# Expert results scattered home and combined in a last stage, or added to the output as they come, in a graph, attention and expert block on one core

## The chip, the cores and the metric

The kernel runs on one core of a Trainium2 chip. The metric is device time in microseconds (us) from one execution to the next result, lower is better. The core has a matrix engine (PE, with its weight loads shown as PEld), a vector engine (DVE), a scalar engine (ACT), GpSimd (POOL), and a sync engine (SP) that here only issues transfers. SP, ACT and POOL can all issue DMAs; in this program POOL issues the indirect ones, which read or write one row per entry of a list of 128 indices.

## What is computed

6250 nodes with 256 features pass through three graph attention layers and a linear attention, both added to the input, and then through an expert layer. Only this last layer is touched by the change. In the reference it reads:

```python
def _moe(tokens, router_w, w1, b1, w2, b2):
    logits = tokens.astype(jnp.float32) @ router_w.astype(jnp.float32).T
    probs = jax.nn.softmax(logits, axis=-1)
    rw, re = jax.lax.top_k(probs, TOP_K)                      # TOP_K = 2 of 8 experts
    rw = rw / jnp.maximum(rw.sum(-1, keepdims=True), 1e-12)
    combine = jnp.zeros((N, E), tokens.dtype).at[jnp.arange(N)[:, None], re].set(rw)
    out = tokens
    for e in range(E):
        h = jax.nn.gelu(tokens @ w1[e] + b1[e], approximate=False)
        y = h @ w2[e] + b2[e]
        out = out + combine[:, e:e + 1] * y
    return out

x = x + graph + attention
x = x + _moe(layernorm(x))
```

Each node thus gets its own row, its normalised row, and the results of two experts, each times a gate share.

## The kernel before

The program runs in blocks, one after the other; all engines meet between two blocks. Nearly all of the span goes to the graph layers (`edge_pass`, three times), which the change leaves alone but for the width of one row. `feed_forward` then runs three blocks.

**route** goes through the 49 tiles of 128 nodes in 8 chunks of 3, 7, ..., 7, 4 tiles. For a chunk SP loads the sum so far (`base_d` to `k_x`, L1515), DVE divides the graph sums and adds them (`average`, L1578 and L1581), and takes the statistics; ACT normalises into `k_tok` (L1738); `rest` (L1607) writes the part of the output that is known, the row plus its normalised row, to `acc`, in SBUF; PE computes the router's scores and DVE picks two experts and works out the two gate shares (L1652, to `f_share`) and a place for the row in each of the two experts' regions of `slots_d`. POOL scatters each row, with its node number and first expert, to both places (L1549, 2 x 49 indirect DMAs). SP also issues the loads of all expert weights here (L1519 to L1523), after the third chunk's load.

**experts** goes through 56 units of 256 rows (2 tiles of 128), all of one expert each. Per unit: SP loads the rows (`x_slots`, L1848), PE transposes them (L1860), multiplies by `w1` (L1870) and, after the gelu on ACT (L1913), by `w2` (L1881); DVE copies the unit's `w1` (L1945), works out where each row's result goes (`homes`, L1931 to L1938) and adds the bias while it reads PSUM into `x_y` (L1951); POOL scatters the results to `homes_d` (L1973, 2 x 56 indirect DMAs). `homes_d` has two rows for each node, one for the first expert and one for the second, and spare rows for the blanks that fill up a unit. So no two scatters write the same row. `x_y` and the index lists have four buffers; a unit's scatter must have landed before the unit four further on may write its index list. POOL waits for the unit's indices and results, and for no scatter until the block ends:

```python
need(pool, homed, n + 1)
need(pool, y_out, n + 1)
pool.sem_inc(T.passed, 1)
for t in range(TILES):
    pool.indirect_dma_start(T.homes_d, ..., y[:, u, t, :], None).then_inc(sent[u], 16)
```

**combine** is the last block. SP loads the two rows of every node back from `homes_d` (L2006, 14 loads in chunks of 7 tiles), DVE multiplies each by its share and adds it to `acc` (L2019, 98 instructions), and ACT stores `acc` to the output (L2029, L2034).

Of the kernel before, what the change touches and what calls it, by code (L numbers as in the profile page):

```python
# [4 lines left out]
F32 = mybir.dt.float32  # L5
# [7 lines left out]
P = 128  # L13
# [58 lines left out]
XROW = FEAT + 2  # L72
# [1338 lines left out]
def feed_forward(nc, T, router_t, w1, b1, w2, b2, out):  # L1411


    with ExitStack() as ctx:
        def sb(name, shape, dt=F32):
            return ctx.enter_context(nc.sbuf_tensor("f_" + name, shape, dt))

        T.share = sb("share", [P, NT, 2])
        T.units = sb("units", [1, 2, UNITS], I32)
        T.expert = sb("expert", [P, UNITS])  # L1420
        T.spare = sb("spare", [P, UNITS, UNIT // P])
# [6 lines left out]
        route(nc, T, router_t, w1, b1, w2, b2)  # L1428
        experts(nc, T)
        combine(nc, T, out)  # L1430


def route(nc, T, router_t, w1, b1, w2, b2):
# [3 lines left out]
    with ExitStack() as ctx:  # L1437
# [15 lines left out]
        wide = [P, G, EXPERTS]  # L1453

# [54 lines left out]
        with nc.Block() as block:  # L1509
            @block.sync  # L1510
            def _(sp):
                sp.dma_start(rt_sb[:, :, :], router_t.rearrange("(c p) n -> p c n", p=P)).then_inc(loaded, 16)
# [12 lines left out]
            @block.gpsimd  # L1525
            def _(pool):
# [10 lines left out]
                pool.iota(T.spare[:, :, :].rearrange("p k t -> p (k t)"), pattern=[[P, UNITS * UNIT // P]],  # L1537
                          base=2 * NODES_PAD, channel_multiplier=1, allow_small_or_imprecise_dtypes=True
                          ).then_inc(ready, 1)
# [17 lines left out]
            def _(dve):  # L1557
# [63 lines left out]
                def picks(n):  # L1621
# [29 lines left out]
                    for i in range(2):  # L1651
                        link(dve.tensor_tensor(T.share[:, FIRST[n]:FIRST[n + 1], i], top[i][:, 0:g], red_, ALU.mult))  # L1652
# [55 lines left out]
                dve.wait_ge(ready, 6 + 2 * len(resets))  # L1708
# [94 lines left out]
def experts(nc, T):  # L1803


    with ExitStack() as ctx:
        def sb(name, shape, dt=F32):
            return ctx.enter_context(nc.sbuf_tensor("x_" + name, shape, dt))
# [4 lines left out]
        def ps(name, width):  # L1813
# [9 lines left out]
        home = sb("home", [P, 2, TILES])  # L1823
        home_i = sb("home_i", [P, IN, TILES], I32)
        x_ps, h_ps, y_ps = ps("x_ps", FC * UNIT), ps("h_ps", FC * 512), ps("y_ps", FC * UNIT)
        turned, x_out, expanded, gelu, contracted, other, homed, y_out, w1_ready = map(sem, (
            "turned", "x_out", "expanded", "gelu", "contracted", "other", "homed", "y_out", "w1_ready"))
# [13 lines left out]
        with nc.Block() as block:  # L1841
# [11 lines left out]
            def _(pe):  # L1853
# [72 lines left out]
            def _(dve):  # L1926
                def homes(n, u):

                    need(dve, x_in[u], routed[u] + 16 * (uses(n, u, IN) + 1))
                    need(dve, homed, n - 1)  # L1930
                    dve.tensor_scalar(home[:, u % 2, :], slots[:, u, :, FEAT + 1], T.expert[:, bass.ds(n, 1)],  # L1931
                                      float(NODES_PAD), ALU.not_equal, ALU.mult).then_inc(other, 1)
                    need(dve, other, 2 * n + 1)
                    dve.tensor_tensor(home[:, u % 2, :], home[:, u % 2, :], slots[:, u, :, FEAT], ALU.add
                                      ).then_inc(other, 1)
                    need(dve, other, 2 * n + 2)
                    need(dve, sent[u], 16 * TILES * uses(n, u, IN))
                    dve.tensor_tensor(home_i[:, u, :].unsqueeze(1), home[:, u % 2, :].unsqueeze(1),  # L1938
                                      T.spare[:, bass.ds(n, 1), :], ALU.min).then_inc(homed, 1)
# [8 lines left out]
                def result(n, u):  # L1948
# [4 lines left out]
                                      ALU.add).then_inc(y_out, 1)  # L1953
# [25 lines left out]


def combine(nc, T, out):


    with ExitStack() as ctx:
        def sem(name):
            return ctx.enter_context(nc.semaphore("c_" + name))

        G = CHUNK_TILES
        CHUNKS = NT // G
        IN = 3  # L1990
        y = ctx.enter_context(nc.sbuf_tensor("c_y", [P, IN, 2, G, FEAT], F32))
        y_in = T.x_in[0:IN]
        base = [16 * slot_total(UNITS, u, len(T.x_in)) + 16 * slot_total(len(ROUTE_SIZES), u, 3) for u in range(IN)]
        half, added, stored = map(sem, ("half", "added", "stored"))

        def acc(t, tiles=1):
            return T.acc[:, t * ROW:(t + tiles) * ROW].rearrange("p (t r) -> p t r", r=ROW)[:, :, 0:FEAT]

        with nc.Block() as block:  # L1999
            @block.sync  # L2000
            def _(sp):
                for n in range(CHUNKS):
                    need(sp, added, G * (n - IN + 1))
                    for i in range(2):
                        at = i * NODES_PAD + n * G * P
                        sp.dma_start(y[:, n % IN, i, :, :], T.homes_d[at:at + G * P, :]  # L2006
                                     .rearrange("(t p) f -> p t f", p=P)).then_inc(y_in[n % IN], 16)

            @block.vector
            def _(dve):  # L2010
                for n in range(CHUNKS):
                    dve.wait_ge(y_in[n % IN], base[n % IN] + 32 * (n // IN + 1))
                    for i in range(2):
                        if i == 1:
                            dve.wait_ge(half, G * (n + 1))
                        for t in range(G):
                            k = n * G + t
                            to = T.acc[:, k * ROW:k * ROW + FEAT]
                            dve.scalar_tensor_tensor(to, y[:, n % IN, i, t, :], T.share[:, k, i:i + 1], to, ALU.mult,  # L2019
                                                     ALU.add).then_inc(added if i else half, 1)  # L2020

            @block.scalar
            def _(act):
                stores = 0
                for n in range(CHUNKS):
                    act.wait_ge(added, G * (n + 1))
                    full = min(NODES - n * G * P, G * P) // P
                    at = n * G * P
                    act.dma_start(out[at:at + full * P, :].rearrange("(t p) f -> p t f", p=P), acc(n * G, full)  # L2029
                                  ).then_inc(stored, 16)  # L2030
                    stores += 1
                    if full < G:
                        at += full * P
                        act.dma_start(out[at:NODES, :], T.acc[0:NODES - at, (n * G + full) * ROW:  # L2034
                                                              (n * G + full) * ROW + FEAT]).then_inc(stored, 16)
                        stores += 1
                act.wait_ge(stored, 16 * stores)
# [6 lines left out]
def program(nc, x, src_t, dst_groups, dst_last, W, al, ar, b, wkv_t, wq, wo_t, bout, router_t, w1, b1, w2, b2,  # L2044
# [9 lines left out]
    T.homes_d = nc.dram_tensor("homes_d", (2 * NODES_PAD + UNITS * UNIT, FEAT), F32, kind="Internal").ap()  # L2054
# [74 lines left out]
```

## Time and profile before

| | |
|---|---|
| median of 3 runs | 6964.34 us (6961.81 to 6970.6) |
| the profiled execution | 6962.18 us, of which the span of its instructions is 6960.5 us |
| busy, share of the span | PE 70%, DVE 71%, ACT 51%, POOL 70% |
| route, from its first instruction to its last scatter's issue | 6467.3 to 6647.5 us |
| experts, first scatter's start to last scatter's end on POOL | 6672.9 to 6887.4 us |
| combine, first load's issue to the end | 6898.6 to 6960.5 us |

Times in a view count from the span's start. A row of the timeline gives start, duration, engine, line, operation, `out<-in` and, in brackets, the idle time before it and who ended it. Names starting with `k_` belong to route, `x_` to experts, `f_` to both, `c_` to combine. An indirect DMA's time on POOL is that of writing its list of addresses; when its data lands is told by the view of DMA issues. Register, branch and semaphore instructions have no row; they show as idle time.

### The profile page before, as it was taken

How to read it: one execution, taken by the hardware profiler on the slowest of the kernel's cores; microseconds unless marked ns; L12 is line 12 of the kernel's file. 1: busy time of each engine (PE TensorE's matmuls, PEld its weight loads, DVE VectorE, ACT ScalarE, POOL GpSimd, SP SyncE). 2: the span in 40 equal slices, each digit the busy share in tenths (PEclk: the TensorE clock that was granted, in tenths of full speed). 3: DMA queues.
4: the chain of work that ended last, by engine and by line, in shares of the span. 5: the costliest groups of instructions: out<-in, count | busy, mean ns of one | idle time of the engine just before them, and what ended most of it. 6: DMA issues, size and time to landing. Idle time of an engine off the chain costs nothing. (4 is left out here: it accounts for less than half of the span.)

```text
span 6960.5 us, 125793 instructions
## 1 busy us (share of the span) xinstructions
PE 4890.4 (70%) x22528; PEld 3539.8 (51%) x22529; DVE 4967.2 (71%) x11921; ACT 3582.6 (51%) x9083; POOL 4872.3 (70%) x5109
## 2 busy tenths in 40 slices
PE   5777777777766677777777766677766777666475
PEld 3555555555545455555555545455545555444464
DVE  6777777777776677777777777667776776777734
ACT  4555556555544555555555554444444444444422
POOL 3777777777773777777777775677777777777542
PEclk8878777777788787878778788888878787887587
DMA  7555555555553555555555554555555555554335
GB/s 212 159 157 161 158 158 159 159 159 158 156 157 112 159 159 160 160 154 160 155 160 159 157 156 115 153 151 150 150 149 152 148 153 151 149 146 138 125 117 185
DMA packets 613032, 1068.08 MB, mean 153 GB/s; under 512 B 201770, under 2 KB 402710, under 8 KB 612634
## 3 DMA queue, kind: packets, MB, share of 16 engines
q0 software_dynamic: 246464, 697.34, 36.6%
q1 hardware_dynamic: 315306, 320.19, 14.8%
q10 hardware_dynamic: 50992, 48.10, 2.1%
q14 instruction: 241, 1.97, 0.1%
q8 instruction: 29, 0.48, 0.0%
HBM read 935.93 MB, written 129.10 MB: 153 GB/s over the span
## 5 line engine op out<-in xcount | busy, mean ns | idle before, releaser
L603 POOL DMA_INDIRECT g_rows<-rows_d,idx x4848 | 4603.4, 950 | 1558.9 <-issue 1440.2
L1110 PE MATMUL sum_ps<-weighted,hot 128*128 128x264 f32 x10848 | 3577.6, 478 | 6.7 <-DVE weighted L827 3.6
L1110 PEld LDWEIGHTS sum_ps<-weighted,hot 128*128 128x128 f32 x10848 | 2395.1, 236 | 484.3 <-issue 88.6
L959 ACT ACTIVATE square<-row,neg_loc 128x128 f32<-128x128 f32 x5424 | 1722.2, 388 | 152.1 <-ACT hot L962 25.3
L827 DVE TENSOR_TENSOR weighted<-g_rows,ex_ps 128x1024 f32<-128x1024 f32 x1356 | 1620.5, 1216 | 168.6 <-ACT ex_ps L975 168.6
L1073 PE MATMUL turn_ps<-ident,e 128*128 128x128 f32 x339 | 132.9, 392 | 1504.7 <-DVE e L761 1504.7
L962 ACT ACTIVATE hot<-square,one 128x512 f32<-128x512 f32 x1356 | 978.9, 722 | 151.4 <-ACT square L959 1.4
L968 ACT ACTIVATE resc<-ex_ps 128x8 f32<-128x8 f32 x339 | 60.1, 177 | 1662.4 <-PE ex_ps L1093 1662.4
L1073 PEld LDWEIGHTS turn_ps<-ident,e 128*128 128x128 f32 x339 | 55.0, 162 | 1680.2 <-issue 994.4
L845 DVE TENSOR_TENSOR acc<-acc,sum_ps 128x264 f32 x1356 | 575.8, 425 | 330.3 <-issue 281.8
L755 DVE TENSOR_TENSOR pre<-g_rows,er_ps 128x32 f32<-128x32 f32 x1356 | 207.7, 206 | 546.3 <-POOLq L587 307.2
L975 ACT ACTIVATE ex_ps<-below_m 128x128 f32<-128x128 f32 x339 | 95.3, 281 | 798.6 <-DVE below_m L818 798.6
L737 DVE TENSOR_SCALAR hot_t<-loc_row,col 128x2176 bf16<-128x2176 bf16 x339 | 449.8, 1327 | 0.0
L1064 PEld LDWEIGHTS er_ps<-er,hot_t 128*128 128x128 bf16 x5424 | 199.9, 100 | 112.2 <-issue 75.3
L767 DVE TENSOR_TENSOR_SCAN er_ps<-flags,turn_ps 128x128 f32<-128x128 f32 x339 | 146.0, 431 | 138.1 <-PE turn_ps L1073 138.1
L1064 PE MATMUL er_ps<-er,hot_t 128*128 x5424 | 195.0, 176 | 51.0 <-DVE hot_t L737 50.5
L818 DVE TENSOR_TENSOR below_m<-e,turn_ps 128x128 f32<-128x128 f32 x339 | 97.4, 287 | 175.6 <-PE turn_ps L1099 174.6
L1099 PE MATMUL turn_ps<-ident,bwd 128*128 128x128 f32 x339 | 120.7, 356 | 127.0 <-DVE bwd L812 126.9
L1973 POOL DMA_INDIRECT homes_d<-x_y,x_home_i x112 | 108.6, 969 | 131.3 <-issue 105.7
L743 DVE TENSOR_REDUCE er_ps<-er_ps 128x128 f32<-128x384 f32 x339 | 189.4, 559 | 2.9 <-PE er_ps L1064 2.9
L835 DVE TENSOR_TENSOR acc<-acc,resc 128x264 f32 x339 | 147.6, 435 | 56.4 <-DVE acc L845 25.8
L1030 PE MATMUL kv_ps<-wkv,m_xt 128*128 128x512 f32 x392 | 187.2, 600 | 0.0
(272 smaller groups left out, 5401.5 us busy)
## 6 DMA issues: line engine op xcount, KB each, us to landing
loc_row<-loc_d SPq DMA_DIRECT2D x339, 512.0 KB
g_rows<-rows_d,idx POOLq DMA_INDIRECT x4848
slots_d<-blank SPq DMA_DIRECT2D x226, 258.0 KB
flags<-flag_d SPq DMA_DIRECT2D x2712, 8.1 KB
m_xt<-xt_d ACTq DMA_DIRECT2D x147, 128.0 KB
x_slots<-slots_d SPq DMA_DIRECT2D x56, 258.0 KB, 2.8
rows_d<-g_rows SPq DMA_DIRECT2D x14, 924.0 KB, 4.2
c_y<-homes_d SPq DMA_DIRECT2D x14, 896.0 KB, 11.5
```

The source lines that it names most:

```text
L603: pool.indirect_dma_start(S.rows[:, at, :], None, T.rows_d[l], bass.IndirectOffsetOnAxis(ap=T.idx[:, u, k * LOT + j:k * LOT + j + 1].bitca ...
L737: dve.tensor_scalar(S.hot_t[:, :, 0:P], S.loc_row[:, u, :], T.col[:, 0:1], None, ALU.is_equal).then_inc(S.hot_t_ready, 1)
L743: dve.tensor_reduce(S.fwd.rearrange("p (t h) -> p t h", h=HEADS).unsqueeze(3), S.er_ps[:, 0:GT * 3 * HEADS].rearrange("p (t k h) -> p t h ...
L755: dve.tensor_tensor(S.pre[:, one].rearrange("p (t h) -> p t h", h=HEADS), el[:, :, :, HD], S.fwd[:, one].rearrange("p (t h) -> p t h", h=H ...
L827: dve.tensor_tensor(out[:, :, 0:HD], raw[:, :, 0:HD], S.ex[:, v * m:(v + 1) * m].unsqueeze(2).to_broadcast([P, m, HD]), ALU.mult).then_inc ...
L845: dve.tensor_tensor(w, w, S.sum_ps[v % SUMS][:, 0:ROW], ALU.add).then_inc(S.added, 1)
L959: nc.scalar.activation(S.square[:, j, :], T.row[:, :], ACT.Square, bias=at).then_inc(S.squared, 1)
L962: nc.scalar.activation(S.hot[:, u, 4 * q:4 * q + 4, :], S.square[:, :, :], ACT.Relu, scale=-1.0, bias=T.one[:, 0:1]).then_inc(S.squares_re ...
L1030: t = nc.tensor.matmul(S.kv_ps[:, :], S.xt[:, c * P:(c + 1) * P], S.wkv[:, c, :], start=(c == 0), stop=(c == FC - 1))
L1064: i = nc.tensor.matmul(S.er_ps[:, t * 3 * HEADS:(t + 1) * 3 * HEADS], S.hot_t[:, t, 0:P], T.er3_flat[:, bass.ds(d[t // BT] * 3 * HEADS, 3 ...
L1073: nc.tensor.transpose(S.e_t, S.e[:, :], T.ident[:, :]).then_inc(S.e_t_ready, 1)
L1110: i = nc.tensor.matmul(S.sum_ps[v % SUMS][:, 0:ROW], S.hot[:, u, t, :], S.weighted[:, u, t, :], start=(t % BT == 0), stop=(t % BT == BT - 1))
```

## The change

Route now stores the known part to the output itself, chunk by chunk; a row carries both gate shares along to the expert's region (`XROW` grows from 258 to 260 numbers); experts multiplies a result by its share and adds it to the output in DRAM by an accumulating scatter. Two units of different experts can hold the same node, and so a unit's scatters wait until those of the unit before have landed. A blank's index lies beyond the last node and its row is left out by the bound. The spare rows, `homes_d` and the block combine are gone.

```diff
-XROW = FEAT + 2
+XROW = FEAT + 4
...
         with nc.Block() as block:                       # route
             @block.sync
             def _(sp):
+                def store(n):
+                    sp.wait_ge(based, n + 1)
+                    full = min(NODES - FIRST[n] * P, SIZES[n] * P) // P
+                    at = FIRST[n] * P
+                    sp.dma_start(out[at:at + full * P, :].rearrange("(t p) f -> p t f", p=P), acc(FIRST[n], full)
+                                 ).then_inc(T.out_stored, 16)
...
                 for n in range(CHUNKS):
                     need(sp, based, n - IN + 1)
                     sp.dma_start(xin[:, n % IN, 0:SIZES[n], :], T.base_d[FIRST[n] * P:FIRST[n + 1] * P, :]
                                  .rearrange("(t p) f -> p t f", p=P)).then_inc(x_in[n % IN], 16)
+                    if n >= IN - 1:
+                        store(n - IN + 1)
                     if n == 2:
                         for to, w in ((T.w1_sb, w1), (T.w2_sb, w2)):
...
+                for n in range(CHUNKS - IN + 1, CHUNKS):
+                    store(n)
...
-                        link(dve.tensor_tensor(T.share[:, FIRST[n]:FIRST[n + 1], i], top[i][:, 0:g], red_, ALU.mult))
+                        link(dve.tensor_tensor(tok[:, u, 0:g, FEAT + 2 + i], top[i][:, 0:g], red_, ALU.mult), wait=i == 1)
...
                 def contract(n, u):                     # experts, PE
-                    need(pe, y_out, n - 1)
+                    need(pe, y_read, n - 1)
...
                 def homes(n, u):                        # experts, DVE
...
+                    expert = slots[:, u, :, FEAT + 1]
+                    need(dve, y_out, n - 1)
+                    for i, op in enumerate((ALU.is_equal, ALU.not_equal)):
+                        dve.scalar_tensor_tensor(part[:, u % 2, i, :], expert, T.expert[:, bass.ds(n, 1)],
+                                                 slots[:, u, :, FEAT + 2 + i], op, ALU.mult).then_inc(other, 1)
                     need(dve, sent[u], 16 * TILES * uses(n, u, IN))
+                    dve.tensor_copy(home_i[:, u, :], slots[:, u, :, FEAT]).then_inc(other, 1)
+                    need(dve, other, 3 * n + 2)
+                    dve.tensor_tensor(share[:, u % 2, :], part[:, u % 2, 0, :], part[:, u % 2, 1, :], ALU.add
+                                      ).then_inc(homed, 1)
...
                 def result(n, u):
...
                     dve.tensor_tensor(y[:, u, :, :], y_ps[u % 2][:, :].rearrange("p (t f) -> p t f", f=FEAT),
                                       b2_flat[:, bass.ds(e * FEAT, FEAT)].unsqueeze(1).to_broadcast([P, TILES, FEAT]),
-                                      ALU.add).then_inc(y_out, 1)
+                                      ALU.add).then_inc(y_read, 1)
+                    need(dve, y_read, n + 1)
+                    need(dve, homed, n + 1)
+                    dve.tensor_tensor(y[:, u, :, :], y[:, u, :, :],
+                                      share[:, u % 2, :].unsqueeze(2).to_broadcast([P, TILES, FEAT]), ALU.mult
+                                      ).then_inc(y_out, 1)
...
                 def step(n, u):                         # experts, POOL
-                    need(pool, homed, n + 1)
+                    need(pool, other, 3 * n + 3)
                     need(pool, y_out, n + 1)
+                    before = (u - 1) % IN
+                    if not isinstance(n, int) or n > 0:
+                        need(pool, sent[before], 16 * TILES * (uses(n, u, IN) + (1 if u else 0)))
                     pool.sem_inc(T.passed, 1)
                     for t in range(TILES):
                         pool.indirect_dma_start(
-                            T.homes_d, bass.IndirectOffsetOnAxis(ap=home_i[:, u, t:t + 1].bitcast(U32), axis=0),
-                            y[:, u, t, :], None).then_inc(sent[u], 16)
+                            out, bass.IndirectOffsetOnAxis(ap=home_i[:, u, t:t + 1].bitcast(U32), axis=0),
+                            y[:, u, t, :], None, bounds_check=NODES - 1, oob_is_err=False,
+                            compute_op=ALU.add).then_inc(sent[u], 16)
+                pool.wait_ge(T.out_stored, 16 * T.out_stores)
                 steps(pool, UNITS, IN, step)
...
-def combine(nc, T, out):
```

On POOL, at the start of the loop of experts, the first of the four units in a round ( `x_homed` and `x_other` tell of the indices, `x_y_out` of the results, `sent` of a landed scatter), before:

```order
L89 UNCONDITIONAL_BRANCH
L89 ISA
L1973 DMA homes_d<-x_y,x_home_i 26880x256 [waits x_homed,x_y_out]
L1973 DMA homes_d<-x_y,x_home_i 26880x256
L81 REGISTER_ALU
```

and after the change:

```order
L89 UNCONDITIONAL_BRANCH
L89 ISA
L81 REGISTER_ALU [waits x_other]
L81 ISA [waits x_y_out]
L1999 DMA out<-x_y,x_home_i 6250x256 [waits sent3]
L1999 DMA out<-x_y,x_home_i 6250x256
```

The first of a unit's two scatters now also waits for the unit before, through its `sent`; the second still follows the first at once.

On SP, in route (`k_based` tells that a chunk's known part is in `acc`), before:

```order
L1515 DMA k_x<-base_d 128x7x256 x2
L1519 DMA f_w<-in_w 128x16x256 x2
L1520 DMA f_b<-in_b 128x2048
L1523 DMA f_b<-in_b 128x16x1
L1515 DMA k_x<-base_d 128x7x256 [waits k_based] x4
L1515 DMA k_x<-base_d 128x4x256 [waits k_based]
```

and after:

```order
L1531 DMA k_x<-base_d 128x7x256 x2
L1519 DMA out<-acc 128x3x256 [waits k_based]
L1537 DMA f_w<-in_w 128x16x256 x2
L1538 DMA f_b<-in_b 128x2048
L1541 DMA f_b<-in_b 128x16x1
L1531 DMA k_x<-base_d 128x7x256 [waits k_based]
L1519 DMA out<-acc 128x7x256 [waits k_based]
```

The first store stands ahead of the weight loads, and the fourth chunk's load behind them; from there a store stands ahead of each load, and three chunks' stores after the last load.

## Rows read from the trace of the kernel before

**Rows 1.** The chain that ended last, two of its pieces: start, duration, what.
```profile
6898.57 0.37 SPq L2006
...
6951.54 1.98 DVE acc L2019 x5
```
**Rows 2.** Windows over experts, the gap behind it, and combine: busy us (instructions), clock, DMA.
```profile
core 0: us, PE busy (x) PEld busy (x) DVE busy (x) ACT busy (x) POOL busy (x), PEclk, DMA share, GB/s
6672.91:6887.44 214.53, 209.84 (x1075) 184.64 (x1073) 91.20 (x270) 82.03 (x160) 108.56 (x112) 1.00 0.41 131
6887.44:6898.57 11.13, 0.00 (x0) 0.00 (x0) 0.00 (x0) 0.00 (x0) 0.00 (x0) 0.50 0.03 12
6898.57:6960.50 61.93, 0.00 (x0) 0.00 (x0) 39.87 (x98) 0.00 (x0) 0.00 (x0) 0.50 0.92 311
```
**Rows 3.** Timeline of experts: the first scatter, one period, and the last unit's first scatter.
```profile
6671.42 0.69 DVE L1951 TENSOR_TENSOR x_y<-x_y_ps,f_b 128x512 f32<-128x512 f32 x1 [3.50 <-PE x_y_ps L1881]
...
6672.91 0.97 POOL L1973 DMA_INDIRECT homes_d<-x_y,x_home_i  x1 [25.37 <-DVE x_home_i L1938]
...
6871.41 0.97 POOL L1973 DMA_INDIRECT homes_d<-x_y,x_home_i  x1 [1.65 <-issue]
...
6872.69 0.97 POOL L1973 DMA_INDIRECT homes_d<-x_y,x_home_i  x1 [0.31 <-issue]
...
6873.83 0.69 DVE L1951 TENSOR_TENSOR x_y<-x_y_ps,f_b 128x512 f32<-128x512 f32 x1 [1.64 <-PE x_y_ps L1881]
...
6875.30 0.97 POOL L1973 DMA_INDIRECT homes_d<-x_y,x_home_i  x1 [1.64 <-issue]
...
6885.20 0.97 POOL L1973 DMA_INDIRECT homes_d<-x_y,x_home_i  x1 [0.30 <-issue]
```
**Rows 4.** Route's timeline, DVE and POOL side by side in the fifth chunk.
```profile
6554.81 2.02 DVE L1578 TENSOR_TENSOR k_graph<-acc,k_den 128x1792 f32<-128x1792 f32 x1
6554.92 2.76 POOL L1549 DMA_INDIRECT slots_d<-k_tok,k_slot_i  x1 [0.30 <-issue]
```
**Rows 5.** Route on POOL from its second chunk on: busy us (instructions), clock, DMA.
```profile
6511.00:6647.60 136.60, 105.90 (x92) 0.50 0.30 106
```
**Rows 6.** Route's timeline: SP's issues, and what the first store and fourth load meet.
```profile
6469.36 6.91 SPq L1519 DMA_DIRECT2D f_w<-in_w  x2
6476.31 5.26 SPq L1520 DMA_DIRECT2D f_b<-in_b  x1
...
6484.30 0.95 DVE L1607 TENSOR_TENSOR acc<-k_x,k_tok 128x768 f32<-128x768 f32 x1
...
6516.40 2.03 DVE L1581 TENSOR_TENSOR k_x<-k_x,k_graph 128x1792 f32<-128x1792 f32 x1
...
6613.59 1.23 DVE L1607 TENSOR_TENSOR acc<-k_x,k_tok 128x1024 f32<-128x1024 f32 x1
...
6658.40 0.43 DVE L1945 COPY x_w_now<-f_w 128x512 f32 x1 [30.83 <-PEq L1509]
```
**Rows 7.** DMA issues, 6480 to 6500 us: issue, KB each, median us to landing.
```profile
k_x<-base_d SPq DMA_DIRECT2D x1, 896.0 KB, 9.5
```
**Rows 8.** DMA issues, 6600 to 6660 us, the same columns.
```profile
slots_d<-k_tok,k_slot_i POOLq DMA_INDIRECT x36, 2.5
x_slots<-slots_d SPq DMA_DIRECT2D x2, 258.0 KB, 2.7
```
**Rows 9.** A group of experts by line and form: busy us, mean ns.
```profile
L1951 DVE TENSOR_TENSOR x_y<-x_y_ps,f_b 128x512 f32<-128x512 f32 x56 | 38.7, 692 | 71.9 <-PE x_y_ps L1881 71.9
```
**Rows 10.** Windows in a graph layer: PE's busy time and its clock.
```profile
5010.00:5015.00 5.00, 1.75 (x7) 0.87 (x7) 2.77 (x11) 2.99 (x7) 3.78 (x5) 1.00 0.53 144
5015.00:5020.00 5.00, 4.74 (x14) 3.15 (x14) 4.05 (x13) 0.18 (x1) 3.78 (x5) 0.52 0.56 152
```
**Rows 11.** Timeline of experts on PE, first unit and a later one.
```profile
6663.72 3.62 PE L1870 MATMUL x_h_ps<-x_xt,x_w_now 128*128 128x256 f32 x8
...
6873.95 1.89 PE L1870 MATMUL x_h_ps<-x_xt,x_w_now 128*128 128x256 f32 x8
```

More of the change, by code:

```diff
@@ L1416, in sb @@
             return ctx.enter_context(nc.sbuf_tensor("f_" + name, shape, dt))
-        T.share = sb("share", [P, NT, 2])
         T.units = sb("units", [1, 2, UNITS], I32)
         T.expert = sb("expert", [P, UNITS])
-        T.spare = sb("spare", [P, UNITS, UNIT // P])
         T.w1_sb = sb("w1", [P, EXPERTS, FC, FEAT])
@@ L1427, in feed_forward, with route @@
         T.w_in = ctx.enter_context(nc.semaphore("f_w_in"))
[L1428 to L1433, printed above, removed]
+        T.out_stored = ctx.enter_context(nc.semaphore("f_out_stored"))
+        T.out_stores = 0
+        route(nc, T, router_t, w1, b1, w2, b2, out)
+        experts(nc, T, out)
+def route(nc, T, router_t, w1, b1, w2, b2, out):
     with ExitStack() as ctx:
@@ L1453, in route, with acc @@
         wide = [P, G, EXPERTS]
+        def acc(t, tiles):
+            return T.acc[:, t * ROW:(t + tiles) * ROW].rearrange("p (t r) -> p t r", r=ROW)[:, :, 0:FEAT]
         def lots(n):
@@ L1511, in _ @@
             def _(sp):
+                def store(n):
[4 more added lines that the diff above has]
+                                 ).then_inc(T.out_stored, 16)
+                    T.out_stores += 1
+                    if full < SIZES[n]:
+                        at += full * P
+                        sp.dma_start(out[at:NODES, :], acc(FIRST[n] + full, 1)[0:NODES - at, 0, :]
+                                     ).then_inc(T.out_stored, 16)
+                        T.out_stores += 1
                 sp.dma_start(rt_sb[:, :, :], router_t.rearrange("(c p) n -> p c n", p=P)).then_inc(loaded, 16)
@@ L1536, in _ @@
                           allow_small_or_imprecise_dtypes=True).then_inc(ready, 1)
-                pool.iota(T.spare[:, :, :].rearrange("p k t -> p (k t)"), pattern=[[P, UNITS * UNIT // P]],
-                          base=2 * NODES_PAD, channel_multiplier=1, allow_small_or_imprecise_dtypes=True
-                          ).then_inc(ready, 1)
                 for g, t in resets.items():
@@ L1706, in unit_table @@
                     link(dve.tensor_scalar(T.expert[:, :], T.expert[:, :], -float(EXPERTS), None, ALU.add))
-                dve.wait_ge(ready, 6 + 2 * len(resets))
+                dve.wait_ge(ready, 5 + 2 * len(resets))
                 link(dve.tensor_scalar(rank[:, :], T.row[:, 0:EXPERTS], float(EXPERTS), None, ALU.subtract))
@@ L1800, in _, with experts @@
                 rank_picks(CHUNKS - 1)
-def experts(nc, T):
+def experts(nc, T, out):
     with ExitStack() as ctx:
@@ L1822, in experts @@
         y = sb("y", [P, IN, TILES, FEAT])
-        home = sb("home", [P, 2, TILES])
+        part = sb("part", [P, 2, 2, TILES])
+        share = sb("share", [P, 2, TILES])
         home_i = sb("home_i", [P, IN, TILES], I32)
         x_ps, h_ps, y_ps = ps("x_ps", FC * UNIT), ps("h_ps", FC * 512), ps("y_ps", FC * UNIT)
-        turned, x_out, expanded, gelu, contracted, other, homed, y_out, w1_ready = map(sem, (
-            "turned", "x_out", "expanded", "gelu", "contracted", "other", "homed", "y_out", "w1_ready"))
+        turned, x_out, expanded, gelu, contracted, other, homed, y_read, y_out, w1_ready = map(sem, (
+            "turned", "x_out", "expanded", "gelu", "contracted", "other", "homed", "y_read", "y_out", "w1_ready"))
         x_in = T.x_in
@@ L1929, in homes @@
                     need(dve, x_in[u], routed[u] + 16 * (uses(n, u, IN) + 1))
[L1930 to L1936, printed above, removed]
+                    expert = slots[:, u, :, FEAT + 1]
[3 more added lines that the diff above has]
+                                                 slots[:, u, :, FEAT + 2 + i], op, ALU.mult).then_inc(other, 1)
                     need(dve, sent[u], 16 * TILES * uses(n, u, IN))
-                    dve.tensor_tensor(home_i[:, u, :].unsqueeze(1), home[:, u % 2, :].unsqueeze(1),
-                                      T.spare[:, bass.ds(n, 1), :], ALU.min).then_inc(homed, 1)
+                    dve.tensor_copy(home_i[:, u, :], slots[:, u, :, FEAT]).then_inc(other, 1)
+                    need(dve, other, 3 * n + 2)
+                    dve.tensor_tensor(share[:, u % 2, :], part[:, u % 2, 0, :], part[:, u % 2, 1, :], ALU.add
+                                      ).then_inc(homed, 1)
                 def fetch_w1(n, u):
@@ L1978, in _ @@
                     pool.wait_ge(sent[u], 16 * TILES * slot_total(UNITS, u, IN))
-def combine(nc, T, out):
[L1984 to L2037, printed above, removed]
@@ L2053, in program @@
     T.slots_d = nc.dram_tensor("slots_d", (2 * NG * 2 * P, XROW), F32, kind="Internal").ap()
-    T.homes_d = nc.dram_tensor("homes_d", (2 * NODES_PAD + UNITS * UNIT, FEAT), F32, kind="Internal").ap()
     T.key_d = nc.dram_tensor("key_d", (VP * BE + 8,), F32, kind="Internal").ap()
```

## The prediction

> **What bounds it now.** I looked first at the chain of waits that ended last, to see which block sets the end. It runs from SP's first load of combine at 6898.57 us through loads from `homes_d` and DVE's additions to the end [rows 1]. So combine stands on the path whole. Then the windows by block: combine lasts 61.9 us with the DMA engines 92% busy and DVE busy 39.9 us, which makes it a matter of transfers [rows 2]. The gap ahead of it, 11.1 us from POOL's last list to the first load, holds no busy engine: the last scatter lands and the engines meet [rows 2]. In experts PE is busy 209.8 of 214.5 us at the full clock, so PE sets the pace there [rows 2]. The timeline shows that pace as the distance between the first scatters of two units, 6871.41 and 6875.30: 3.89 us [rows 3]. POOL is busy 108.6 us of it and waits for results [rows 2]. Whether it keeps time to wait after the change is the question.
>
> **What goes.** Combine, 61.9 us, all of it on the path [rows 2]. The gap of 11.1 us stays: the last scatter must land, POOL closes its block and the engines meet, only now at the end of the program.
>
> **Route.** Eight chunks of the known part go out here, some 6.4 MB. From its second chunk on POOL spends 105.9 of 136.6 us writing lists, 92 of them, with the same pause of 0.30 us after each (shown for one in [rows 4]; 92 x 0.30 = 28 us make up most of the rest), while the DMA engines are only 30% busy [rows 5]. So POOL bounds route, and stores on SP's queue have room. What is queued behind the new waits on SP: the first store waits for the first chunk's `acc`, which is written by 6485.25, and the weight loads, so far issued at 6469, stand behind it [rows 6]. Their issues take 6.9 + 5.3 us, so the fourth chunk's load, the next on the queue, leaves at about 6498; with the 9.5 us that a load landed in beside the weights [rows 7] it is there at about 6508. DVE wants it at 6516.4 [rows 6]: 8 us to spare. The weights are wanted at 6658.4 [rows 6], 160 us later. The last stores wait for the last chunk's `acc`, written at 6614.8, and experts starts 43 us behind that, so POOL's wait for them is free [rows 6]. The loss of cover would show as DVE waiting for `k_x`, at most some 10 us once. The wider row (1040 bytes for 1032) and the two shares written into it I cost at nothing: the shares take the place of two instructions of the same size, and POOL covers them. A list of spare rows less on POOL is 0.2 us in a stretch where it waits anyway.
>
> **Experts, the engines.** DVE multiplies a result by its share: 512 columns from SBUF. The nearest row is the addition of the same shape, 0.69 us [rows 9]. It lies between PE's result and POOL's list, so the first scatter starts at 6672.91 + 0.69 = 6673.6 [rows 3]. Later ones are not delayed by it if POOL is the slower, since there are four buffers and POOL then finds results ready. PE waits for the addition alone. One more small operation for the shares changes nothing there.
>
> **Experts, the new wait.** POOL may issue a unit's first scatter only when both of the unit before have landed. The period then is a loop of three parts:
> - From the release to the first list: the addition ends at 6873.83 + 0.69 = 6874.52 and the list starts at 6875.30 [rows 3], so 0.78 us. The added register work stands ahead of the last wait and is done by then.
> - From the first to the second list: 6872.69 - 6871.41 = 1.28 us [rows 3].
> - From the second list's start until its data has landed: 2.5 us for a scatter of 128 rows that only writes [rows 8].
>
> That is 4.56 us, already over PE's 3.89. The price of adding in place of writing stands in no row; I bound it. Below: nothing, T = 4.56 us. Above: landing takes a whole further load from DRAM, as the unit's load of 258 KB does in 2.7 us, issue included [rows 8], and each list grows by half, since a row has two sources and a target in place of a source and a target (estimate, half of 0.97 = 0.48 us, twice in the loop): T = 4.56 + 2.7 + 0.96 = 8.2 us. I take 1.0 us for reading the rows first, nearer to the lower end because a load's issue and completion are not paid twice, and 0.2 us a list: T = 4.56 + 1.0 + 0.4 = 5.96 us.
>
> **The sum.** The first scatter starts at 6673.6, 55 periods of T follow, and from the last unit's first list to the end it takes what it took to the first load of combine, 6898.57 - 6885.20 = 13.4 us [rows 1, 3], and the added part of a period, T - 4.56. So the span is 6673.6 + 55 T + 13.4 + T - 4.56 = 6682.4 + 56 T.
> - T = 5.96: 7016.2 us; with the 1.7 us by which the profiled time exceeds its span, 7018 us. Against the profiled 6962.2 us, which is 0.03% below the median, that is +56 us: 116 us lost in 56 longer periods, 2 us at both ends, 62 us gained.
> - T = 4.56: 6937.8, so 6939.5 us. T = 8.2: 7141.6, so 7143 us.
> - Even at T = 4.97. A change within 0.2% (14 us, about what a measurement can tell) lies between T = 4.72 and 5.21.
>
> **A rule weighed.** The row says 2.5 us from issue to landing, and that 258 KB instead of 128 KB add only some 0.2 us [rows 8]. The Trainium skill, DMA: Bandwidth & Descriptors, section Anatomy of one DMA, gives a DMA from POOL about 2.0 us fixed, mostly the receipt of the last write, plus its bytes at 436 GB/s. By it a scatter of 131 KB takes 2.3 us (estimate), near the row, and adding costs only the second read, 0.3 us (estimate): the period would be about 4.7 us and the time within 0.2% or just under. The same page, Rules for kernel authors, asks that an accumulating DMA wait for the semaphore of an earlier one on the same bytes. That speaks against the change: it lays the fixed part bare 56 times. No run here shows an accumulating DMA.
>
> **The rivals.**
> 1. Faster: the sum is done on the way and costs POOL and the landing next to nothing. The mechanism is the same loop at 4.56 to 4.72 us; for it speaks that data of twice the size lands only 0.2 us later [rows 8]; against it that a target in DRAM must be read before it is written, which no scatter here does. It decides below an added 0.16 us a unit. 6940 to 6948 us; chance 0.08.
> 2. No change: only the bytes read double, 0.2 to 0.6 us a unit. T = 4.72 to 5.21, about 6962 us; chance 0.16.
> 3. Much slower: rows are added one after the other in each DMA engine, or the list takes half as long again. T from 7.0 to 8.5, 7076 to 7160 us, say 7120; chance 0.16. To this belongs a collision: DVE's operation with two inputs in SBUF stretched POOL's list from 0.97 to 2.76 us in route [rows 4], and the new multiplication has two inputs in SBUF. Its 0.6 us would come on top of a period where it meets a list: up to 34 us in all.
> 4. PE's clock: with gaps of 2 us in each period PE may drop to 1.2 GHz. In a graph layer it did after 5 us with PE busy for 1.75 us [rows 10]. At that clock one of its three steps takes 3.62 in place of 1.89 us [rows 11], a unit some 7.4 us, and PE would bound: 7098 us. Against it: PE is then never idle, and in experts never idle it rose to the full clock within the first units [rows 11]. Chance 0.04.
>
> **The numbers.** The forecast, the new wait as the pace at T from 5.2 to 7.0, has 0.56; its likeliest value is 7018 us. The range leaves out about 1 in 10 on each side: from T = 4.8 (6953 us) to 8.3 (7149 us). Faster by over 0.2% is rival 1, 0.08; within it rival 2, 0.16; slower the rest, 0.76.
>
> **What would show it.** Right: POOL's first list of each unit ends a wait that a landing ended, its period is about 6 us and even; PE's busy share in experts falls to near 65%; the DMA engines carry 6.4 MB more in route and route's end does not move; the end comes some 13 us behind the last unit's first list. Wrong: a period near 3.9 us with POOL waiting for DVE (then PE still bounds), route's last scatter issued later than 6647.5, or lists of POOL much longer than 0.97 us, which would put the loss on POOL instead of the landing.

## The result, and the profile after

The changed kernel takes 7047.4 us (median of 4 runs, 7045.1 to 7059.4) against 6963.1 us of the kernel before (4 runs, 6959.2 to 6970.6): a ratio of 1.0121, 95% interval [1.0108, 1.0134]. It is slower by 84 us; 56 us were forecast, with a range that holds 7047.

The profiled execution is the longest of the four, 7059.4 us with a span of 7057.7 us. Some 11 us of its distance to before's profile arose ahead of the change: route starts at 6478.2 us in place of 6467.3. So stretches are compared below, not positions.

The first view is the windows, cut as those of before: POOL's lists in route as in [rows 5], then experts and what follows, as in [rows 2].

```profile
core 0: us, PE busy (x) PEld busy (x) DVE busy (x) ACT busy (x) POOL busy (x), PEclk, DMA share, GB/s
6522.00:6658.60 136.60, 55.54 (x252) 52.69 (x251) 94.27 (x337) 43.23 (x75) 105.76 (x92) 0.50 0.47 154
6685.08:7049.06 363.98, 244.76 (x1071) 202.31 (x1069) 129.29 (x379) 81.55 (x159) 185.51 (x112) 0.89 0.44 73
7049.06:7057.70 8.64, 0.00 (x0) 0.00 (x0) 0.00 (x0) 0.00 (x0) 0.00 (x1) 0.50 0.01 0
```

In route POOL writes its 92 lists in 105.8 us, as before, while the DMA engines go from 30% to 47% and from 106 to 154 GB/s: 48 GB/s for 136.6 us are the 6.5 MB of stores. Experts is the place of the loss: 364.0 us from the first list to the end of the last, in place of 214.5. PE is busy for 67% of it, so PE sets the pace no longer. Combine is gone, and the last row is all that is left of the end. So 149.5 us are lost in experts, 61.9 won in combine, and 2.5 at the end of the last list (8.6 in place of 11.1).

The timeline shows the loop, to be held against [rows 3]: the first list, two periods of POOL with DVE's multiplication and a step of PE, the last unit.

```profile
6685.08 1.61 POOL L1999 DMA_INDIRECT out<-x_y,x_home_i  x1 [26.36 <-DVE x_home_i L1954]
...
6712.36 1.55 POOL L1999 DMA_INDIRECT out<-x_y,x_home_i  x1 [3.12 <-DMA out<-x_y,x_home_i]
...
6713.26 3.78 PE L1888 MATMUL x_h_ps<-x_xt,x_w_now 128*128 128x256 f32 x8 [2.98 <-DVE x_w_now L1963]
...
6714.09 0.69 DVE L1974 TENSOR_TENSOR x_y<-x_y,x_share 128x512 f32<-128x512 f32 x1
6714.22 1.99 POOL L1999 DMA_INDIRECT out<-x_y,x_home_i  x1 [0.30 <-issue]
...
6719.08 1.55 POOL L1999 DMA_INDIRECT out<-x_y,x_home_i  x1 [2.87 <-DMA out<-x_y,x_home_i]
...
6720.91 0.74 DVE L1974 TENSOR_TENSOR x_y<-x_y,x_share 128x512 f32<-128x512 f32 x1
6720.93 1.55 POOL L1999 DMA_INDIRECT out<-x_y,x_home_i  x1 [0.30 <-issue]
...
6725.55 1.55 POOL L1999 DMA_INDIRECT out<-x_y,x_home_i  x1 [3.06 <-issue]
...
7045.66 1.55 POOL L1999 DMA_INDIRECT out<-x_y,x_home_i  x1 [2.01 <-issue]
7047.51 1.55 POOL L1999 DMA_INDIRECT out<-x_y,x_home_i  x1 [0.30 <-issue]
```

From the first unit's first list to the last one's it is (7045.66 - 6685.08) / 55 = 6.556 us a unit, where 5.96 were forecast and 3.89 stood before. A period is a list, 0.30 us, a list, and a pause of some 3 us. "DMA" in the brackets of the pause is the wait for the landing; where it reads "issue" (6725.55), the few register instructions behind that wait came last. What was not forecast is at the front of the rows: a list that adds takes 1.55 us, one that wrote took 0.97, and where DVE multiplies in the same moment 1.99 us (6714.22). Taken over all units, from the groups by line (busy us, mean ns | idle time before them and who ended it):

```profile
L1999 POOL DMA_INDIRECT out<-x_y,x_home_i x112 | 185.5, 1656 | 204.8 <-issue 92.1 <-DMA out<-x_y,x_home_i 82.2 <-DVE x_home_i L1954 29.9
```

That is 3.31 us of lists a unit (185.5 / 56), which leaves 6.556 - 3.31 - 0.30 = 2.94 us for the pause.

### The profile page after: what moved, and what is told of

Same layout as the page of the kernel before. It is cut to its first block and busy times, and to the rows that moved or that the text cites. A ratio compares the mean times of both kernels' runs of the same rounds, so it can differ in the third digit from the quotient of the medians.

```text
span 7057.7 us, 125895 instructions
## 1 busy us (share of the span) xinstructions
PE 4921.2 (70%) x22528; PEld 3562.8 (50%) x22529; DVE 4965.2 (70%) x11935; ACT 3582.9 (51%) x9083; POOL 4956.7 (70%) x5108
## 3 DMA queue, kind: packets, MB, share of 16 engines
q14 instruction: 241, 1.97, 0.1%
## 5 line engine op out<-in xcount | busy, mean ns | idle before, releaser
L1999 POOL DMA_INDIRECT out<-x_y,x_home_i x112 | 185.5, 1656 | 204.8 <-issue 92.1
L1888 PE MATMUL x_h_ps<-x_xt,x_w_now 128*128 128x256 f32 x448 | 130.5, 443 | 91.1 <-issue 55.8
```

The lines of the kernel that those rows point to most:

```text
L1999: pool.indirect_dma_start(out, bass.IndirectOffsetOnAxis(ap=home_i[:, u, t:t + 1].bitcast(U32), axis=0), y[:, u, t, :], None, bounds_check ...
```

## The experiments

Theory A, from these rows: the loss is the wait for the landing in each unit, as forecast, and adding costs more than was put into it. In every experiment T is the mean period, from the first list of the first unit to that of the last, read from that run's trace, and the prediction's own formula gives the time that belongs to it: 6682.4 + 56 T + 1.7. Each set of runs had its own runs of the kernel before; their medians differ by up to half a per cent between sets (6963 to 6995 us), so where sets are compared, the ratios are.

### Writing in place of adding (e1)

```diff
-                            y[:, u, t, :], None, bounds_check=NODES - 1, oob_is_err=False,
-                            compute_op=ALU.add).then_inc(sent[u], 16)
+                            y[:, u, t, :], None, bounds_check=NODES - 1, oob_is_err=False).then_inc(sent[u], 16)
```

> The scatters write in place of adding, so the sum in the output is left out; wait, bound and order stay. Theory A (the wait sets the pace, and adding made both lists and landings longer than I had assumed): POOL's list falls from 1.55 to about 1.0 to 1.1 us, the landing from 3.8 to about 2.7 us, the period from 6.56 to 4.8 us, so 56 x 1.75 = 98 us less than the 7047 us of the changed kernel, about 6950 us. Rival B (the bound on the indices is what makes a list longer): lists stay at 1.55 us, landing about 3.3 us, period about 6.0 us, about 7015 us. Rival C (any serial wait costs this, adding is free): 7047 us.

Measured: 6958.8 us (6953.1 to 6962.8), a ratio to before of 0.9986 [0.9976, 0.9995]. POOL's group by line, then the timeline with the first unit, a period and the last unit:

```profile
L1999 POOL DMA_INDIRECT out<-x_y,x_home_i x112 | 111.5, 995 | 184.9 <-issue 82.3 <-DMA out<-x_y,x_home_i 73.3 <-DVE x_home_i L1954 29.4
```

```profile
6676.76 1.01 POOL L1999 DMA_INDIRECT out<-x_y,x_home_i  x1 [26.40 <-DVE x_home_i L1954]
...
6723.23 0.98 POOL L1999 DMA_INDIRECT out<-x_y,x_home_i  x1 [2.63 <-DMA out<-x_y,x_home_i]
6724.52 0.98 POOL L1999 DMA_INDIRECT out<-x_y,x_home_i  x1 [0.31 <-issue]
6728.22 0.98 POOL L1999 DMA_INDIRECT out<-x_y,x_home_i  x1 [2.72 <-issue]
...
6944.50 0.98 POOL L1999 DMA_INDIRECT out<-x_y,x_home_i  x1 [1.97 <-issue]
```

T = (6944.50 - 6676.76) / 55 = 4.868 us, and the formula gives 6956.7 us. So rivals B and C fall: with the bound on the indices kept, a list takes 0.98 us; the bound is not what lengthens it, adding is. With scatters that write, the wait eats nearly all that leaving out combine gives (0.14% is left). What adding puts on top, while the wait stands in each unit, is 6.556 - 4.868 = 1.69 us a unit, and that is the loss against before. Of that 1.32 us are the two lists (3.31 against 1.99) and 0.36 the pause (2.94 against 4.868 - 1.99 - 0.30 = 2.58).

### Without the multiplication (e2)

```diff
-                    need(pe, y_read, n - 1)
+                    need(pe, y_out, n - 1)
...
-                              ALU.add).then_inc(y_read, 1)
-                    need(dve, y_read, n + 1)
-                    need(dve, homed, n + 1)
-                    dve.tensor_tensor(y[:, u, :, :], y[:, u, :, :],
-                                      share[:, u % 2, :].unsqueeze(2).to_broadcast([P, TILES, FEAT]), ALU.mult
-                                      ).then_inc(y_out, 1)
+                              ALU.add).then_inc(y_out, 1)
```

> The multiplication by the gate share is left out (results are added unweighted). If the collision of that multiplication with POOL's lists sets the longer ones (1.99 us beside it, 1.55 us else; mean 1.66): both lists of a unit fall to 1.55 us, the period by about 0.2 us, 11 us in all, about 7036 us. If the multiplication itself stands in the loop (0.7 us a unit): about 7008 us. If it is wholly hidden: 7047 us and lists as before.

Measured: 7038.0 us (7036.6 to 7039.6), a ratio of 1.0101 [1.0085, 1.0116]. POOL's group, then the first lists of the first and the last unit in the timeline:

```profile
L1994 POOL DMA_INDIRECT out<-x_y,x_home_i x112 | 174.3, 1556 | 204.5 <-DMA out<-x_y,x_home_i 83.1 <-issue 78.6 <-DVE x_home_i L1954 29.4
```

```profile
6673.12 1.61 POOL L1994 DMA_INDIRECT out<-x_y,x_home_i  x1 [25.66 <-DVE x_home_i L1954]
...
7022.86 1.55 POOL L1994 DMA_INDIRECT out<-x_y,x_home_i  x1 [2.01 <-issue]
```

T = (7022.86 - 6673.12) / 55 = 6.359 us. POOL's idle time is nearly the same, 204.5 us after 204.8; its lists lose 11.2 us, which is all of the difference in the period: 0.2 us a unit, 56 times. So the multiplication is outside the loop and costs only by its collision with a list. The interval overlaps that of the changed kernel; the size stands on the rows, not on the times.

### A second wait in each unit (e4)

```diff
                     for t in range(TILES):
+                        if t > 0:
+                            need(pool, first, 16 * (n + 1))
+                            pool.sem_inc(T.passed, 1)
                         pool.indirect_dma_start(
...
-                            compute_op=ALU.add).then_inc(sent[u], 16)
+                            compute_op=ALU.add).then_inc(sent[u] if t else first, 16)
```

(`first` is a semaphore of its own; the counts of `sent` are halved to fit.)

> A second wait of the same kind in each unit: the second scatter waits until the first has landed. Theory A: a scatter alone takes 0.86 us from release to list and 3.8 us from list to landing; two of them in line make the period 9.3 us in place of 6.56, 56 x 2.75 = 154 us more, about 7201 us. If something else than the wait sets the 6.56 us (lists, DMA bytes), the added wait is partly covered and the time stays below 7150 us.

Measured: 7206.1 us (7206.06 and 7206.16), a ratio of 1.0341 [1.0322, 1.0360]. The timeline, with both lists of a unit behind a landing:

```profile
6677.16 1.61 POOL L2002 DMA_INDIRECT out<-x_y,x_home_i  x1 [26.24 <-DVE x_home_i L1954]
...
6727.46 1.55 POOL L2002 DMA_INDIRECT out<-x_y,x_home_i  x1 [3.08 <-DMA out<-x_y,x_home_i]
6732.31 1.55 POOL L2002 DMA_INDIRECT out<-x_y,x_home_i  x1 [3.30 <-DMA out<-x_y,x_home_i]
...
7190.36 1.55 POOL L2002 DMA_INDIRECT out<-x_y,x_home_i  x1 [2.02 <-issue]
```

T = (7190.36 - 6677.16) / 55 = 9.331 us; the formula gives 7206.6. Each further wait of this kind is paid in full, nothing covers it: POOL and the landing are one loop.

### The wait only where the expert changes (e3)

Two units of one expert hold no node in common, since a node takes an expert at most once. So an order is needed only between units of different experts. A third row of the unit table holds 0 where a unit's expert is that of the unit before, else 32. A unit waits for the three units before it by counts that this row raises (the fourth before is past already, since its buffer is free).

```diff
...
-                    before = (u - 1) % IN
-                    if not isinstance(n, int) or n > 0:
-                        need(pool, sent[before], 16 * TILES * (uses(n, u, IN) + (1 if u else 0)))
+                    if r is None:
+                        for d in range(1, min(n, IN - 1) + 1):
+                            pool.wait_ge(sent[(u - d) % IN], 16 * TILES * (n // IN + (1 if u >= d else 0)))
+                    else:
+                        other_expert = pool.value_load(T.units[0:1, 2, bass.ds(n, 1)], min_val=0, max_val=16 * TILES)
+                        for d in range(1, IN):
+                            pool.wait_ge(sent[(u - d) % IN],
+                                         16 * TILES * r + other_expert + (16 * TILES if u >= d else 0))
...
```

(`r` is the round of four units behind the first, and None in the first two rounds, which wait each time.)

> The wait for the units before stands only where a unit's expert is another than that of the unit before it (and in the first eight units); two units of one expert hold no node in common, so their sums need no order. A third row of the unit table, three operations on DVE more in route. Theory A (the wait is the loss): POOL then issues back to back, 2 x 1.55 + 2 x 0.3 to 0.5 = about 4.0 us a unit in 41 units, 6.6 us in the 7 first and in 7 changes: 41 x 4.0 + 15 x 6.6 = 263 us in place of 367, so about 6943 us, faster than the kernel before by some 20 us. Rival D (adding DMAs queue behind each other, so that the longer lists or the DMA engines bound without the wait as well): the period stays near 6 us and the time above 7010 us.

Measured: 6933.1 us (6931.7 to 6934.5), a ratio of 0.9950 [0.9936, 0.9963]: faster than the kernel before. The timeline within an expert and across a change to the next:

```profile
6737.82 1.55 POOL L2009 DMA_INDIRECT out<-x_y,x_home_i  x1 [0.30 <-DMA out<-x_y,x_home_i]
6739.68 1.55 POOL L2009 DMA_INDIRECT out<-x_y,x_home_i  x1 [0.30 <-DVE x_y L1979]
6741.53 1.55 POOL L2009 DMA_INDIRECT out<-x_y,x_home_i  x1 [0.30 <-issue]
6743.39 1.55 POOL L2009 DMA_INDIRECT out<-x_y,x_home_i  x1 [0.30 <-issue]
6748.05 1.55 POOL L2009 DMA_INDIRECT out<-x_y,x_home_i  x1 [3.11 <-DMA out<-x_y,x_home_i]
```

Within an expert the lists follow each other at 0.30 us, 3.71 us a unit (6737.82 to 6741.53); the change to the next expert, at 6748.05, is the one that waits, 3.11 us. In all 13 of 55 units wait: the first seven behind unit 0, and six changes after them. A landing takes a median of 3.8 us from its issue, after 4.0 in the changed kernel. So at this pace adding DMAs do not hold one another up, and rival D falls. With the same long lists, the same multiplication and the same landings, 1.7% of the time (1.0121 against 0.9950, some 119 us) goes by taking the wait away where it guards nothing: the loss is that wait.

The same kernel with scatters that write (e6):

> e3_expert_wait with scatters that write in place of adding; the sum in the output is left out. What adding still costs where the wait is rare: by theory A the 14 waited periods fall by 1.7 us each (e1 against the changed kernel), 24 us, and the others stay at PE's 3.7 to 3.9 us, so about 6909 us. Rival: the adding scatters' longer time in the DMA engines also slows the units' loads or POOL between waits; then it is below 6900 us.

Measured: 6910.3 us (6900.9 to 6913.4), a ratio of 0.9905 [0.9890, 0.9920]. Against e3's 0.9950 it is 31 us less, where 24 were expected. With the wait rare, adding costs some 30 us (the two intervals leave room for some 15 us either way) in place of the 1.69 x 56 = 95 us that it costs with a wait in each unit.

### No wait in the first units either (e5)

As in e3, but the first two rounds too follow the table. (So that no count waited for is zero, POOL first sends eight scatters with all rows out of bounds.) The diff is against e3:

```diff
...
-                for n in range(2 * IN):
-                    step(n, n % IN, None)
-                with pool.Fori(1, UNITS // IN - 1) as r:
+                for u in range(IN):
+                    for t in range(TILES):
+                        pool.indirect_dma_start(
+                            out, bass.IndirectOffsetOnAxis(ap=nowhere[:, 0:1].bitcast(U32), axis=0),
+                            T.w2_sb[:, 0, 0, :], None, bounds_check=NODES - 1, oob_is_err=False,
+                            compute_op=ALU.add).then_inc(sent[u], 16)
+                for n in range(IN):
+                    step(n, n, 0)
+                with pool.Fori(1, UNITS // IN) as r:
...
```

> As e3_expert_wait, but the first eight units too wait only where the expert changes. (Before the first unit POOL sends eight scatters with all rows out of bounds, which add nothing, so that the counts waited for are never zero; it does that while it would wait for the first result.) In e3 the first seven periods took 6.6 to 7.3 us, and the units within an expert 3.7 to 4.0. Theory A: the first seven come down to PE's or POOL's 3.7 to 3.9 us, 7 x 3.0 = 21 us less than e3's 6933 us, about 6912 us. Rival: PE's lower clock in the first units or the results' late start hides the waits there, and the time stays at 6930 us.

Measured: 6913.8 us (6913.2 to 6919.9), a ratio of 0.9913 [0.9900, 0.9927]. The windows show who sets the pace now:

```profile
6687.40:6906.00 218.60, 211.09 (x1071) 184.02 (x1069) 125.95 (x379) 81.70 (x159) 170.52 (x107) 1.00 0.74 121
```

PE is busy 211.1 of 218.6 us at the full clock, as in [rows 2], and the DMA engines are at 74%. The wait stands at the 7 changes of expert alone. POOL has little room left: back to back its two lists and pauses are 3.7 us a unit, PE's pace is 3.89. It is faster than the kernel before by 0.9%, and than the changed kernel by 2.1% (1.0121 against 0.9913).

### The stores of route alone (e7)

The kernel before with `store(n)` and its place on SP's queue as in the diff of the change, into a tensor of its own:

```diff
+                    if n >= IN - 1:
+                        store(n - IN + 1)
                     if n == 2:
...
+                for n in range(CHUNKS - IN + 1, CHUNKS):
+                    store(n)
+                sp.wait_ge(T.out_stored, 16 * T.out_stores)
```

> The kernel before, with the eight chunks of the known part stored in route by SP as the changed kernel does it, into a tensor of their own, and the weight loads behind the first store; nothing else is changed. By the prediction the stores and the moved loads cost nothing: route's end does not move, same time as the kernel before (6963 to 6969 us) within 0.2%. Rival: DVE waits for the fourth chunk's load or POOL's lists wait behind the stores: up to 10 us more.

Measured: 6977.1 us (6968.9 to 6978.5) against 6974.7 us of before in the same set: a ratio of 1.0000 [0.9991, 1.0009]. The stores and the moved weights cost nothing, to within 6 us. The wider row and the two shares in it are not part of this run.

### Half a row (e8)

```diff
...
-                            out, bass.IndirectOffsetOnAxis(ap=home_i[:, u, t:t + 1].bitcast(U32), axis=0),
-                            y[:, u, t, :], None, bounds_check=NODES - 1, oob_is_err=False,
+                            halves, bass.IndirectOffsetOnAxis(ap=home_i[:, u, t:t + 1].bitcast(U32), axis=0),
+                            y[:, u, t, 0:FEAT // 2], None, bounds_check=2 * NODES - 1, oob_is_err=False,
```

(`halves` is the output as rows of 128 columns; the indices are doubled; the rest of the edit is not shown.)

> The changed kernel with scatters that add the first 128 columns of a row alone; the other 128 columns of the expert part are left out. It asks whether the longer list and landing go by rows or by bytes. By rows: the list stays at 1.55 us, a packet of 512 B takes nearly the 0.102 us of one of 1024 B, the period stays at 6.4 to 6.6 us and the time at 7040 to 7050 us. By bytes: lists about 1.27 us (half of the 0.57 us that adding put on), packets 0.05 us, the landing about 0.5 us sooner after the list; the period about 5.5 us, about 6990 us.

Measured: 7051.6 us (7047.5 to 7057.0) against 6995.3 us of before in the same set, a ratio of 1.0081 [1.0064, 1.0098]. The same two views:

```profile
L1999 POOL DMA_INDIRECT out<-x_y,x_home_i x112 | 185.9, 1660 | 183.9 <-issue 82.0 <-DMA out<-x_y,x_home_i 71.4 <-DVE x_home_i L1954 29.9
```

```profile
6696.52 1.61 POOL L1999 DMA_INDIRECT out<-x_y,x_home_i  x1 [26.34 <-DVE x_home_i L1954]
...
7036.64 1.55 POOL L1999 DMA_INDIRECT out<-x_y,x_home_i  x1 [2.01 <-issue]
```

Neither of the two pictures holds alone. The lists are as long as with whole rows (185.9 us): they go by rows. T is (7036.64 - 6696.52) / 55 = 6.184 us, 0.37 us less, and all of that is the pause, 6.184 - 3.32 - 0.30 = 2.56 us, as short as with writing whole rows (2.58): the pause of an adding scatter shrinks with the bytes. Whether that of a writing one does too was not run. The ratios agree, 1.0121 - 1.0081 = 0.4%, 28 us, for 0.37 x 56 = 21. The formula gives 7030.4 us, 21 less than measured, in a set where the kernel before too is slower, by 32 us.

The ends of these traces show the same from another side. The last units move no rows, so they hold only blanks: for the changed kernel the queue moves next to nothing from 7036 to 7052 us (packets, MB, share of the DMA engines).

```profile
q0 software_dynamic: 864, 0.01, 2.7%
```

Behind such a unit the pause is 2.01 us adding (7045.66), 2.01 adding half rows (7036.64) and 1.97 writing (6944.50 in e1), and its adding lists still take 1.55 us. So the longer list is paid even where no row moves, and what a pause has beyond some 2.0 us comes with the rows that move.

## Why the prediction was right

**The loop.** It is the one that was forecast: POOL's first list ends a wait that a landing ended, PE's share fell to 67% (65 forecast), and the formula made from it, given each trace's T, holds for four kernels with other periods. Over the 6963.1 us of the kernel before it gives 0.9991 for e1 (measured 0.9986), 1.0111 for e2 (1.0101), 1.0350 for e4 (1.0341) and 1.0097 for e8 (1.0081): within each interval, always a little high. The break-even of T = 4.97 fits too: at 4.868 the ratio is 0.9986.

**The size.** The term that was mis-sized is the price of adding: "1.0 us for reading the rows first" and "0.2 us a list". The lists took most of it and the landing little:

| us a unit | forecast | after | writing (e1) |
|---|---|---|---|
| two lists | 2 x 1.17 = 2.34 | 3.31 | 1.99 |
| between them | 0.31 | 0.30 | 0.30 |
| end of the second list to the next first | 3.31 | 2.94 | 2.58 |
| T | 5.96 | 6.56 | 4.87 |

A list grew by 0.57 us (1.55 against 0.98), more than my upper bound of 0.48, which was an estimate from sources and targets and from no row. The part behind the list grew by 0.36 where I had put 1.0. The collision is in the 3.31 too: 0.2 us a unit, 11 us in all, where the third rival gave it up to 34. And the base of the loop was 4.87, not 4.56: the pause was taken from route's landing of 2.5 us [rows 8], and behind a scatter of experts that only writes it is 0.27 us longer. T is 0.60 us over the forecast, 56 x 0.6 = 33 us, which puts 7018 at 7051; measured is 7047. That it is no more is luck in part: the lists came out 0.97 us a unit over the forecast and the pause 0.37 under it.

One of the prediction's own signs of being wrong came true: "lists of POOL much longer than 0.97 us, which would put the loss on POOL instead of the landing". Of the 1.69 us that adding puts on a unit, 1.32 are POOL's lists. The wait is still what makes them count: where it stands only at the changes of expert, lists as long (1.55 us) go with a kernel faster than the one before (e5, 0.9913).

**The rule weighed.** By the Trainium skill, DMA: Bandwidth & Descriptors, Anatomy of one DMA, the period of adding scatters came out at about 4.7 us (estimate) and the time within 0.2%. The runs decide against that: it was 6.56 us. For scatters that write, its 2.3 us give a period of 0.78 + 1.28 + 2.3 = 4.4 us (estimate); e1 measured 4.87. The wait that the same page of the Trainium skill asks for (Rules for kernel authors) is for the same bytes; by e5 that is in 7 of 55 places here, not in all.

**The parts at no cost.** Route's end did not move: from its first instruction to the end of its last list 180.5 us (6478.2 to 6658.7) after 180.2 before, and e7 shows the stores alone at a ratio of 1.0000. The multiplication was to delay only the first scatter, by 0.69 us: POOL's wait for it is 26.36 us in place of 25.37 [rows 3]. That is 0.99. Without the multiplication (e2) the wait is 25.66, so some 0.7 of it is the multiplication; where the rest comes from no run separates.

**The end.** It came 7057.70 - 7045.66 = 12.0 us behind the last unit's first list; "some 13 us" were forecast.

**The rivals.** The first two fall with T. The third, "the list takes half as long again", is what happened on POOL (1.55 is 1.6 times 0.97), but the rest of its price, a much later landing, did not come. Of the fourth one half is true: PE's clock did fall in places, 0.89 in the mean of experts; at 6713.26 us a step took 3.78 us in place of 1.89, as in [rows 11]. The period there was 6.72 us (6712.36 to 6719.08), with its pause ended by the landing, so PE did not set it. Two stretches of the changed kernel, one at the full clock and one at a lower mean, say the same (columns as in the first view; the clock is the third number from the end):

```profile
6865.00:6895.00 30.00, 19.18 (x94) 16.09 (x94) 10.48 (x32) 7.13 (x14) 15.33 (x9) 1.00 0.49 82
6925.00:6955.00 30.00, 23.34 (x91) 18.96 (x91) 10.54 (x31) 7.13 (x14) 15.31 (x9) 0.84 0.51 85
```

In the first the periods are 6.5 to 7.1 us, in the second 6.4 to 6.9: they do not grow as the clock falls.

## What to carry to other kernels

A wait for a landing in each step is priced from its loop: list, issue of the next one, landing, release; and each part has to be taken from an operation that does the same thing, since here the two lists that add, not the landing, held most of the price. Before a pass over the data is replaced by adding DMAs with an order, ask which of them can meet in the same bytes: here 7 changes of expert in 55 steps, and with the wait there alone the change gains 0.9% in place of losing 1.2%. A kernel with one wait more (e4) and one with the added operation taken back (e1) separate the wait from the operation in two runs.

## What the runs showed of the hardware

A scatter that adds is a dearer transfer than one that writes the same rows. The DMA queue's share between 6700 and 6880 us, packets and MB, for the changed kernel:

```profile
q0 software_dynamic: 7827, 6.77, 31.8%
```

and for the same kernel writing (e1):

```profile
q0 software_dynamic: 3504, 8.93, 12.7%
```

By the MB the adding scatters hold the DMA engines (31.8 / 6.77) / (12.7 / 8.93) = 3.3 times as long, in packets that are smaller by a factor of (8.93 / 3504) / (6.77 / 7827) = 2.9. Yet in e5, with the DMA engines busy for 74% of the time (all queues together), PE still kept its pace. POOL's list is 0.57 us longer when it adds (1.55 against 0.98), and no shorter for half a row or for blanks. And two operations of different engines meet again as in [rows 4]: DVE's multiplication with both inputs in SBUF stretched a list from 1.55 to 1.99 us, where it began shortly before the list; begun with it (6720.91), it took 0.74 us in place of 0.69 and the list kept its 1.55.
